# All block transposes as DMA transposes, a fourth PSUM pair, and a buffer of their own for the output weights

### Which function is being tuned?

```python
def ffn(x):                       # x: rows of 1024
    h = x @ weight @ aux_weight1 @ aux_weight2
    return tanh(h + bias)

def attn(x):                      # linear attention, sums over a sequence
    Q, K, V = elu(x@Wq + bq) + 1, elu(x@Wk + bk) + 1, x@Wv + bv
    KV, Ksum = sum_s(K * V), sum_s(K)
    V = Q * KV / (Q * Ksum + 1e-06)
    return gelu(V @ Wo + bo)

x = x + 0.5 * ffn(layernorm(x))
x = x + attn(layernorm(x))
x = x + 0.5 * ffn(layernorm(x))
```

### What was edited?

The two PSUM banks `psT` go, and with them TensorE's transposes, their identity and the copies out. ScalarE's queue instead issues one DMA transpose for each 128 x 1024 bf16 block, SBUF to SBUF. The banks become a fourth pair `pp`, and banks are dealt out anew. `Wo` gets a buffer `W4`, loaded right behind `Wq`; the attention output `Vb` moves into `W1` as `Ab`. The order of work of ScalarE, VectorE and TensorE in the second pass changes around it.

```diff
-    PP = [nc.alloc_psum_tensor(f"pp{i}", [128, D], F32).ap() for i in range(3)]
-    psT = [nc.alloc_psum_tensor(f"psT{i}", [128, D], BF16).ap() for i in range(2)]
+    Ab = [W1[:, 4 * D * i: 4 * D * i + 4 * D] for i in range(2)]
+    PP = [nc.alloc_psum_tensor(f"pp{i}", [128, D], F32).ap() for i in range(4)]
...
         load(W3, wq_d, s_wq)
+        load(W4, wo_d, s_wo)
...
-        g.wait_ge(p_k, 8 * NT)
-        load(W1, wo_d, s_wo)
...
-        def block_transpose(bank, u):
-            for c in range(NCH):
-                ins = t.transpose(out=bank[:, 128 * c: 128 * c + 128], in_=u[:, 128 * c: 128 * c + 128], identity=ibf)
-            return ins
...
-        def u1_out(b):
-            a.wait_ge(p_t1, b + 1)
+        def u1_turn(b):
+            a.wait_ge(v_n1, b + 1)
             if b >= 4:
                 a.wait_ge(p_f1, b - 3)
-            a.activation(out=UF[b % 4], in_=psT[0], func=AF.Copy).then_inc(a_t1, 1)
+            a.dma_start(out=UF[b % 4].rearrange("p (c t) -> p c t", t=128), in_=U1BUF(b),
+                        transpose=True).then_inc(s_u1t[b % 4], 16)
...
         def norm2(b):
             a.wait_ge(g_r2, b + 1)
             if b >= 2:
-                a.wait_ge(p_t2, b - 1)
+                a.wait_ge(s_u2t[(b - 2) % 4], 16 * ((b - 2) // 4 + 1))
...
-            a.activation(out=fm[:, :, 128 * (b % 4): 128 * (b % 4) + 128],
-                         in_=psT[1].rearrange("p (c t) -> p c t", t=128), func=AF.Copy).then_inc(a_t2, 1)
+            a.dma_start(out=fm[:, :, 128 * (b % 4): 128 * (b % 4) + 128], in_=U[2 + b % 2],
+                        transpose=True).then_inc(s_u2t[b % 4], 16)
...
         for j in range(-7, NB):
             k, q = j // 4, j % 4
             if 0 <= j + 6 < NB:
                 tanh1(j + 6)
             if j >= 0:
                 k_out(k, 2 * q)
-            if 4 <= j + 7 < NB:
-                u1_out(j + 7)
+            if 6 <= j + 8 < NB:
+                u1_turn(j + 8)
             if 0 <= j + 5 < NB:
                 norm2(j + 5)
-            if 0 <= j + 4 < NB:
-                u2_out(j + 4)
             if j >= 0:
                 k_out(k, 2 * q + 1)
+            if 0 <= j + 5 < NB:
+                u2_turn(j + 5)
...
+        def u3_turn(b):
+            a.wait_ge(g_n3, b + 1)
+            a.wait_ge(p_f1, NB)
+            if b >= 4:
+                a.wait_ge(p_f2, b - 3)
+            a.dma_start(out=UF[b % 4].rearrange("p (c t) -> p c t", t=128), in_=U[b % 4],
+                        transpose=True).then_inc(s_u3t[b % 4], 16)
...
             q_chunk(k, 2)
             if k >= 1:
-                u3_transpose(4 * (k - 1) + 0)
+                ffn2(k - 1, 0)
             q_chunk(k, 3)
             q_chunk(k, 4)
             q_chunk(k, 5)
-            if k >= 1:
-                ffn2(k - 1, 0)
-                u3_transpose(4 * (k - 1) + 1)
             q_chunk(k, 6)
             if k >= 1:
-                u3_transpose(4 * (k - 1) + 2)
                 ffn2(k - 1, 1)
```

More of the change, by code:

```diff
@@ L55, in build_program @@
     RR = [sb(f"rr{i}", TILE) for i in range(4)]
-    Vb = [sb(f"vb{i}", 4 * D, BF16) for i in range(2)]
-    ibf = sb("ibf", 128, BF16)
+    W4 = sb("W4", NCH * D, BF16)
     bcol = {n: sb(n + "_s", NCH) for n in ("bq", "bk", "bv")}
@@ L66, in build_program @@
     c_mhalf, c_eps6 = sb("c_mhalf", 1), sb("c_eps6", 1)
+    Ab = [W1[:, 4 * D * i: 4 * D * i + 4 * D] for i in range(2)]
     Tf = [W2.bitcast(F32)[:, D * i: D * i + D] for i in range(4)]
-    PP = [nc.alloc_psum_tensor(f"pp{i}", [128, D], F32).ap() for i in range(3)]
-    psT = [nc.alloc_psum_tensor(f"psT{i}", [128, D], BF16).ap() for i in range(2)]
-    PB = [PP[i // 2][:, 512 * (i % 2): 512 * (i % 2) + 512] for i in range(6)] + [p.bitcast(F32) for p in psT]
+    PP = [nc.alloc_psum_tensor(f"pp{i}", [128, D], F32).ap() for i in range(4)]
+    HB = [PP[i // 2][:, 512 * (i % 2): 512 * (i % 2) + 512] for i in range(8)]
     sem = nc.alloc_semaphore
-    s_ibf, s_bcol, s_bf, s_bo = sem("s_ibf"), sem("s_bcol"), sem("s_bf"), sem("s_bo")
+    s_bcol, s_bf, s_bo = sem("s_bcol"), sem("s_bf"), sem("s_bo")
     s_w1 = [[sem(f"s_w1_{h}_{c}") for c in range(NCH)] for h in range(2)]
@@ L85, in build_program @@
     s_out = [sem(f"s_out{i}") for i in range(3)]
-    p_pt, p_m, p_t1, p_f1, p_t2, p_k, p_v = (sem(n) for n in ("p_pt", "p_m", "p_t1", "p_f1", "p_t2", "p_k", "p_v"))
-    p_q, p_t3, p_o, p_f2 = (sem(n) for n in ("p_q", "p_t3", "p_o", "p_f2"))
+    s_u1t = [sem(f"s_u1t{i}") for i in range(4)]
+    s_u2t = [sem(f"s_u2t{i}") for i in range(4)]
+    s_u3t = [sem(f"s_u3t{i}") for i in range(4)]
+    p_pt, p_m, p_f1, p_k, p_v = (sem(n) for n in ("p_pt", "p_m", "p_f1", "p_k", "p_v"))
+    p_q, p_o, p_f2 = (sem(n) for n in ("p_q", "p_o", "p_f2"))
     a_nb = sem("a_nb")
-    a_pt, a_m, a_t1, a_th1, a_n2, a_t2, a_kr = (sem(n) for n in ("a_pt", "a_m", "a_t1", "a_th1", "a_n2", "a_t2", "a_kr"))
+    a_pt, a_m, a_th1, a_n2, a_kr = (sem(n) for n in ("a_pt", "a_m", "a_th1", "a_n2", "a_kr"))
     a_q, a_ln, a_w, a_g, a_th2 = (sem(n) for n in ("a_q", "a_ln", "a_w", "a_g", "a_th2"))
@@ L96, in build_program @@
         sem(n) for n in ("v_const", "v_s1", "v_n1", "v_b1", "v_y1", "v_s2", "v_kv", "v_sum"))
-    v_qf, v_V, v_t3, v_bo, v_y2, v_s3, v_bf, v_out = (
-        sem(n) for n in ("v_qf", "v_V", "v_t3", "v_bo", "v_y2", "v_s3", "v_bf", "v_out"))
+    v_qf, v_V, v_bo, v_y2, v_s3, v_bf, v_out = (
+        sem(n) for n in ("v_qf", "v_V", "v_bo", "v_y2", "v_s3", "v_bf", "v_out"))
     g_r1, g_r2, g_n3 = sem("g_r1"), sem("g_r2"), sem("g_n3")
@@ L104, in yslot, with fpair @@
         return (k + 1) % 3
[L106 to L109, removed]
+    OPAIR = [PP[3], PP[2], PP[1], PP[3]]
     def qbank(k, c):
-        return HB[c % 6] if k == 0 else HB[QHALF[c]]
+        return HB[(0, 1, 6, 7, 2, 3, 4, 5)[c] if k == 0 else (1, 4, 6, 2, 4, 7, 1, 6)[c]]
+    def fpair(k, q):
+        return PP[(0, 1, 1, 0)[q] if k + 1 < NT else q]
     def U1BUF(b):
@@ L117, in F1PAIR @@
     def F1PAIR(b):
-        return PP[b % 3] if b < 7 else PP[0]
+        return PP[b % 4] if b < 7 else PP[3 * (b % 2)]
     def kbank(c):
@@ L126, in sync_program @@
     def sync_program(s):
-        s.dma_start(out=ibf, in_=ibf_d).then_inc(s_ibf, 16)
         for n in ("bq", "bk", "bv"):
@@ L147, in sync_program @@
             s.dma_start(out=y1sp[k], in_=XR[k % 3]).then_inc(s_y1st[k % 3], 16)
-            s.wait_ge(a_t2, 4 * (k + 1))
+            for q in range(4):
+                s.wait_ge(s_u2t[q], 16 * (k + 1))
             s.dma_start(out=u2sp[k], in_=U2F[k % 2]).then_inc(s_u2st[k % 2], 16)
@@ L260, in gpsimd_program @@
         g.wait_ge(a_n2, NB)
-        g.wait_ge(p_t2, NB)
+        for q in range(4):
+            g.wait_ge(s_u1t[q], 16 * (NB // 4))
+            g.wait_ge(s_u2t[q], 16 * (NB // 4))
         for b in range(NB):
@@ L274, in tensor_program @@
                             t.wait_ge(v_pt, m // 2 + 1)
-                    ins = t.matmul(out=PB[m], lhsT=W2[:, D * c + 128 * m: D * c + 128 * m + 128],
+                    ins = t.matmul(out=HB[m], lhsT=W2[:, D * c + 128 * m: D * c + 128 * m + 128],
                                    rhs=W1[:, D * c + 512 * h: D * c + 512 * h + 512],
@@ L281, in m_matmul @@
         def m_matmul(m, h, c, bank):
-            return t.matmul(out=bank, lhsT=Vb[c // 4][:, D * (c % 4) + 128 * m: D * (c % 4) + 128 * m + 128],
+            return t.matmul(out=bank, lhsT=W4[:, D * c + 128 * m: D * c + 128 * m + 128],
                             rhs=W3[:, D * c + 512 * h: D * c + 512 * h + 512],
@@ L309, in chunk_matmul @@
             return ins
-        def block_transpose(bank, u):
-            for c in range(NCH):
-                ins = t.transpose(out=bank[:, 128 * c: 128 * c + 128], in_=u[:, 128 * c: 128 * c + 128], identity=ibf)
-            return ins
         def ffn1(b):
[L317 to L321, removed]
+            if b >= 9:
+                t.wait_ge(v_b1, b - 1)
+            elif b >= 4:
+                t.wait_ge(v_b1, b - 3)
+            t.wait_ge(s_u1t[b % 4], 16 * (b // 4 + 1))
             for h in range(2):
@@ L332, in ffn1 @@
             ins.then_inc(p_f1, 1)
[L334 to L344, removed]
         def k_chunk(k, c):
             if c == 0:
-                t.wait_ge(a_t2, 4 * k + 4)
+                for q in range(4):
+                    t.wait_ge(s_u2t[q], 16 * (k + 1))
             n = 8 * k + c
@@ L401, in q_chunk @@
             if k >= 1:
-                if c in (0, 3):
+                if c == 0:
+                    if k == 1:
+                        t.wait_ge(a_q, 2)
+                    else:
+                        t.wait_ge(v_bf, 4 * (k - 1))
+                elif c == 1:
                     t.wait_ge(v_bo, 4 * (k - 1) + 2)
-                elif c in (1, 2):
+                elif c in (2, 5):
                     t.wait_ge(v_bo, 4 * k)
+                elif c == 3:
+                    t.wait_ge(v_bo, 4 * (k - 1) + 3)
                 elif c == 4:
```

(159 more changed lines are left out.)

47 lines of the change are left out of this document (9 added, 38 removed).

### What does the profiler show before the change?

How to read it: one execution, slowest core, us unless ns; L and a number is a source line. 1 busy time by engine, 2 the same in 40 slices (tenths; PEclk the granted TensorE clock), 3 DMA queues, 4 the chain that set the end, 5 groups by cost and what they waited for, 6 DMA issues and landing times.

```text
span 1539.7 us, 25214 instructions; the slowest of 8 cores (1535.6 to 1539.7 us)
## 1 busy us (share of the span) xinstructions
PE 1473.4 (96%) x7780; PEld 714.5 (46%) x7936; DVE 1190.0 (77%) x2078; ACT 924.6 (60%) x1265; POOL 333.9 (22%) x424
## 2 busy tenths in 40 slices
PE   6968999999999999999997999999999999999996
PEld 2434454444444444454443444444444444444442
DVE  0368887887888878787644788888888988888886
ACT  0245556565655656556546767666777767666772
POOL 4112111111111111111000333222223333222223
PEclk9989999999999999999998999999999999999998
DMA  9994424224442423441057003333332233333212
GB/s 150 201 211 151 137 84 135 91 104 137 137 136 84 136 89 106 137 137 75 36 191 191 29 32 133 137 137 137 137 111 92 100 120 127 137 137 137 110 47 91
DMA packets 36642, 185.17 MB, mean 120 GB/s; under 512 B 3488, under 2 KB 5536, under 8 KB 28320
## 3 DMA queue, kind: packets, MB, share of 16 engines
q1 hardware_dynamic: 27744, 168.88, 31.9%
q0 software_dynamic: 8768, 14.68, 6.5%
HBM read 114.34 MB, written 83.89 MB: 129 GB/s over the span
## 4 chain that ended last, share of the span: by engine, by line
PE 90%; DMA 5%; POOL 1%; issue 1%; DVE 1%; ACT 0%; DVEq 0%; POOLq 0%; ACTq 0%; SPq 0%
PE pp L307 42%; PE pp L457 14%; PE pp L300 14%; PE pp L328 14%; PE psT L313 5%; DMA W<-A 3%; DMA W<-Wo 2%; DMA xr<-x 1%; POOL W L191 1%; DVEq L672 0%; DVE bst L670 0%; DVE tr L701 0%; DVE xr L705 0%; POOL u L257 0%; ACT uf L527 0%
## 5 line engine op out<-in xcount | busy, mean ns | idle before, releaser
L307 PE MATMUL pp<-u2f,W 128*128 128x512 bf16 x2986 | 682.0, 379 | 5.7 <-ACT u2f L559 1.3
L307 PEld LDWEIGHTS pp<-u2f,W 128*128 128x128 bf16 x3072 | 294.2, 98 | 329.1 <-issue 4.4
L328 PE MATMUL pp<-Mb,uf 128*128 128x512 bf16 x1006 | 233.4, 383 | 8.6 <-ACT uf L527 7.6
L457 PE MATMUL pp<-W,vb 128*128 128x512 bf16 x1005 | 225.4, 383 | 11.5 <-DMA W<-Wo 10.5
L540 ACT ACTIVATE tr<-tr 128x1024 f32<-128x1024 f32 x64 | 67.6, 1057 | 274.9 <-DVE tr L701 274.8
L300 PE MATMUL pp<-Mb,uf 128*128 128x512 bf16 x996 | 228.7, 382 | 1.5
L211 POOL TENSOR_TENSOR rs<-rs,c_mhalf 128x1 f32<-128x1 f32 x64 | 82.4, 1287 | 374.8 <-DVE rs L687 374.8
L457 PEld LDWEIGHTS pp<-W,vb 128*128 128x128 bf16 x1024 | 100.9, 99 | 133.7 <-issue 14.7
L328 PEld LDWEIGHTS pp<-Mb,uf 128*128 128x128 bf16 x1024 | 100.9, 99 | 130.1 <-issue 12.6
L614 ACT ACTIVATE tr<-tr 128x1024 f32<-128x1024 f32 x64 | 67.7, 1058 | 147.8 <-DVE tr L815 147.8
L300 PEld LDWEIGHTS pp<-Mb,uf 128*128 128x128 bf16 x1024 | 99.4, 98 | 114.6 <-issue 2.7
(11 more groups left out here) (65 smaller groups left out, 1684.2 us busy)
## 6 DMA issues: line engine op xcount, KB each, us to landing
xr<-x SPq DMA_DIRECT2D x16, 2048.0 KB, 13.5
y1sp<-xr SPq DMA_DIRECT2D x16, 2048.0 KB, 7.4
xr<-y1sp SPq DMA_DIRECT2D x16, 2048.0 KB, 10.1
out<-xr SPq DMA_DIRECT2D x64, 512.0 KB, 2.9
u2sp<-u2f SPq DMA_DIRECT2D x16, 1024.0 KB, 6.2
u2f<-u2sp SPq DMA_DIRECT2D x16, 1024.0 KB, 12.1
W<-A POOLq DMA_DIRECT2D x16, 256.0 KB, 22.6
W<-Wt POOLq DMA_DIRECT2D x16, 128.0 KB, 18.6
```

The costliest lines, as they stand in the source:

```text
L307: ins = t.matmul(out=bank, lhsT=w[:, D * d + 128 * c: D * d + 128 * c + 128], rhs=fm[:, TILE * d: TILE * d + TILE], start=(d == 0), stop=( ...
L328: ins = t.matmul(out=F1PAIR(b)[:, 512 * h: 512 * h + 512], lhsT=UF[b % 4][:, 128 * c: 128 * c + 128], rhs=Mb[:, D * c + 512 * h: D * c + 5 ...
L457: ins = t.matmul(out=OPAIR[q][:, 512 * h: 512 * h + 512], lhsT=Vb[k % 2][:, TILE * c + 128 * q: TILE * c + 128 * q + 128], rhs=W1[:, D * c ...
```

### What were the times without the change?

| what | before |
|---|---|
| time, median of 3 runs (lowest to highest) | 1540.58 us (1539.75 to 1541.39) |
| the profiled execution: its own time, its span | 1541.21 us, 1539.7 us |
| spans of the 8 cores | 1535.6 to 1539.7 us |
| TensorE, matmuls busy | 1473.4 us (96%) |
| VectorE busy | 1190.0 us (77%) |
| ScalarE busy | 924.6 us (60%) |
| GpSimd busy | 333.9 us (22%) |
| DMA moved | 185.17 MB, mean 120 GB/s |

### What happened to the run time?

The edit saved 2.7% of the run time.

The changed kernel takes 1500.53 us (median of 4 runs, 1499.82 to 1500.89) against 1540.58 us, faster by 40 us; the ratio is 0.9733, 95% interval 0.972 to 0.9745. The profiled execution took 1500.87 us. All times here are of executions in which no die ran at a lower clock than the other.

The account below looks back on a forecast made before the run. TensorE was taken to bound both passes, its transposes lying on the chain. Removing them and the output-weight wait gives about 95 us, less 10 for start and tail: 1540 - 95 + 10 = 1455 us, 8 times in 10 between 1420 and 1620.

Parts of the forecast that it names:

- the term for start and tail: Start, where transposes meet weight loads, and tail, where the last transposes' latency stands bare: 10 us taken off the gain.
- the transposes: Both passes: TensorE's transposes removed, 0.45 us for each of 192 blocks, 86 us gained.
- the wait for the output weights with the lower clock behind it: TensorE's wait for the output weights goes, 10.5 us, with perhaps 3 us of lower clock behind it.
- about 95: Whole kernel: total gain from what the change removes, about 95 us, before 10 us off for start and tail.
- the DMA engines stay under 0.9 in the first pass: First pass: DMA share 0.38 plus 0.16 for two transposes per block; under 0.9 even at a third of that rate.
- its rival: First pass: each transpose holds 16 DMA engines 5 us, 14.3 us per block, about 1720 us; slower overall had chance 0.32.
- the weak term: Price of a DMA transpose, shown by no row; two per block put at 0.16 more DMA share, plain-transfer rate.
- the 2 us allowed: Both passes: ScalarE's free time, about 0.4 and 0.3, holds 2 us of issue per transpose.

### Why was the prediction right in its direction and wrong in its size?

The main cause of the measured gain: TensorE bounds both passes, and its transposes left it. A block of the first pass went from 11.25 to 10.36 us, a tile of the second from 43.22 to 41.82 us; together 71 us. (The fourth PSUM pair and the new order of work came with it; what they do alone was not measured.) The main cause that only 40 us remain: at the start, DMA transposes share the DMA engines with the loads of weights and rows, and the first K product comes 33 us later (159.4 instead of 126.2 us). Without the four loads of `Wk`, `Wv`, `Wq` and `Wo`, the changed kernel takes 1459.3 us and the kernel before 1535.1, each in one execution: the change is then worth 76 us by the spans, and its start is 2.5 us shorter than that of the kernel before. The forecast was 1455 us, a gain of 85; measured are 1500.5, a gain of 40. Of the 45 us between them, 22 are the term for start and tail (10 us forecast, 33.3 - 1.2 measured), 15.5 the transposes (86 and 71) and 12 the wait for the output weights with the lower clock behind it (13.5 and 1.6), less 5 because these two terms add up to 99.9 us and were entered as about 95.

- The forecast: 192 blocks at 0.45 us of TensorE each, 86 us. Right for the first pass: 0.89 us per block with its two transposes. In the second pass a tile gained 1.40 us, 0.35 for each of its four transposes: the four stretches of 0.45 us are gone, but the Q products of a tile now take 14.20 us, by their starts, instead of 13.81. And some of the first blocks lie in the start. So it is 71 us instead of 86.
- The forecast: the wait of 10.5 us for the output weights goes, with perhaps 3 us of lower clock behind it. Wrong. The lower clock was there (in the kernel before 63 matmuls behind the wait took 16.92 us, 13.98 in later tiles), but taking the wait away gained nothing: the kernel before with only the buffer for `Wo` took 1540.40 us (ratio 0.9999). The wait went, and behind it stood one of 8.5 us for the attention output of the first tile, which ScalarE and VectorE make; the next tile began 0.2 us later than before. In the changed kernel the stretch is 1.6 us shorter.
- The forecast: 10 us off for the start, "where transposes meet the weight loads", and for the tail, "where the last transposes' latency stands bare". This is the step that failed most. The meeting was named and sized far too low: 33 us at the start alone. (The tail is 1.2 us shorter: TensorE waits 8.7 us for the last transposes there, and waited 7.5 us for their inputs before.) The forecast worked out the DMA engines' load from the steady pass only, 0.38. At the start they are full from 60 to 130 us (a share of 0.92 over 60 to 160 us), as they were from 60 to 110 us in the kernel before (0.74), where its trace could have shown it. There a transpose lands late: the first, issued at 65 us and needed at 75, let TensorE go on at 96. The engine that issues is held too: ScalarE stood 24 us in the issue of the second transpose, and the evictions and transposes behind it in program order came late. How the 33 us divide between late landing and the held ScalarE is not shown; no run issues the transposes from another engine. Idle for 7 to 21 us at a time, TensorE fell to its lower clock level (a granted clock of 0.50 behind the longest wait, 0.55 behind the last), so that the block behind the last wait took 6.42 instead of 3.62 us.
- Which load? With `Wo` alone moved into the first pass the first K product came at 146.2 us and the kernel took 1495.6 and 1496.3 us; the waits of 22.3 us for the first transpose and 6.9 us for `Mb` stayed. With all four loads behind the first four transposes it came at 131.5 us and the kernel took 1480.7 to 1487.6 us. So `Wo` makes 13 us at the start (of which 4.7 were left at the end). The three loads that were there already make 28 more (118.0 us without the four); with TensorE's transposes, leaving the loads out moved the first K product by 5.6 us only, from 126.2 to 120.6.
- The forecast: the DMA engines stay under 0.9 in the first pass; its rival: a transpose holds the 16 engines for 5 us. The first is right for the steady pass, the second refuted. The queue of the transposes moved 50.36 MB in 19.0% of the span, 1.5 us of 16 engines per transpose, and the first pass's share was 0.67. Two transposes take 0.29 of a block's 10.36 us, where 0.16 had been put at the rate of plain transfers; the weak term, as the forecast called it, was nearly twice as large and did no harm there. ScalarE's issue, 1.25 us, fits into the 2 us allowed.

### What carries over to other kernels?

Work that moves from a compute engine to the DMA engines has to be priced in every stage by the DMA load of that stage: here a steady pass with 0.38 took it without a wait that cost time (TensorE worked 398 of 400 us), while a start that loads weights with the engines full turned it into waits on the critical path, and into a held issuing engine. So move loads that are needed late before putting transfers that are waited for on the same engines; here that took 13 to 20 us off. And a wait that ends last is worth only what lies between it and the next one: look which chain ends right behind it before counting it as gain.

### What did the runs show of the hardware?

- A DMA transpose of 128 x 1024 bf16 took 3.1 us from issue to landing (median of those into `uf`; the longest took 41.8) and mostly 1.25 us of issue on ScalarE's queue. Its 202752 / 192 = 1056 packets have 248 bytes on average. By its queue's row it moves 50.36 MB in 0.190 x 1499.3 = 285 us, 177 GB/s, while the plain transfers of q1 move 168.84 MB in 496 us, 340 GB/s.
- The Trainium skill, "Advanced Engine Details and Errata", section "X-Bar Transpose (TRN2)", says that transpose DMAs are as fast as regular ones; here, from SBUF to SBUF beside other traffic, they had half the rate by the times of their packets (177 against 340 GB/s).
- The issue of a DMA is not always short: 24 us for one transpose while the DMA engines were full (a share of 1.06 to 1.14), at most 7 us without the weight loads. The Trainium skill, "DMA: Bandwidth & Descriptors", section "Issuing engines are not separate DMA queues", says that all issuing engines share the same 16 DMA engines and interleave; the traces agree, as GpSimd's loads slowed ScalarE's transposes. That the issue is usually small beside the transfer, as the same section has it, did not hold here: it was 1.25 us of 3.1 in the steady passes, and 24 us of at most 41.8 at the start.
